# A transformer block with gated experts: weights loaded during attention, softmax sums inverted by batch, the scaling of attention outputs moved behind the gate weights, a shorter gate softmax

## The chip, the cores and the metric

The kernel is one program on one core of a Trainium2 chip. The core has five engines that run at the same time and meet at semaphores: TensorE (PE; its weight loads are listed as PEld) multiplies matrices into PSUM, VectorE (DVE) and ScalarE (ACT) work element by element, GpSimd (POOL) works on SBUF alone, and SyncE (SP) issues DMA transfers. The metric is the device time of one execution in microseconds; lower is better.

## The reference

Four batches of 1024 tokens of 256 numbers go through a block of two halves. In the first, a normalised and modulated `h` goes through 16 heads of attention with a position bias; in the second through a gate that weighs eight experts. Cut to the second half, which most of the change is about (`x` is the output of the first, `_L0_attn_ref` ends with `out @ Wout + b_out`):

```
x = x + ga * _L0_attn_ref(h, Wq, Wkv, Wout, b_out, pos_emb)
h = _layernorm(x, axis=-1) * (1 + cb) + sb
# feed-forward, x := h
gate_logits = softmax(x @ gate_w + gate_b, axis=-1)          # 8 experts
selected = (gate_logits >= 0.1).astype(x.dtype)
weights = gate_logits * selected
wsum = jnp.sum(weights, axis=-1, keepdims=True)
weights = weights / jnp.where(wsum == 0, jnp.ones_like(wsum), wsum)
for e in range(8):
    out = out + weights[:, e:e + 1] * (x @ expert_w[e] + expert_b[e])
x = x + gb * out
```

## The kernel before, in words

The program is a row of blocks, each closed by a barrier of all engines.

`prologue` (`L43`) makes the modulation, the normalised input transposed (`hT`, stored to DRAM by batch) and `gates`, the two products' factors `ga` and `gb` spread over 128 partitions. It stores `gates` to DRAM (`L107`) and waits for that store before the block ends. GpSimd also makes a table `cM` (`L120` to `L122`), which the fallback alone reads.

`near_attention` (`L218`) runs 32 pairs of heads, each in four units of 512 queries ("slots", numbered `s`). SP loads the next pair's `hT` and weights (`load_pair`), places the split parts of q and k (`place_parts`, which waits for VectorE's `lo_set`) and stores each unit's output, not yet divided by its softmax sum, to `attnT_scratch` and the sum to `sums_scratch`. The first and the last round of the loop are written out; the rounds between are one loop in the program.

`coverage` (`L1481`) counts whether the window of 192 positions missed anything and puts the count into `flag`. `fill` (`L1886`) sets constants for a fallback, and `attention` (`L840`) is that fallback over all positions: every engine loads `flag` into a register and jumps over it when the flag is zero (`guarded`, `L1461`). For these inputs the jump is taken.

`feed_forward` (`L1515`) works on 32 tiles of 128 tokens. SP first loads the sums, all weights and `gates`; VectorE inverts the sums in one operation (`L1765`), SP stores the reciprocals to DRAM and, when that store has landed, loads per tile `xr` (the residual), `aT` (attention outputs, transposed) and `rc` (the reciprocals, each row spread over 64 partitions, in two halves). Two buffers of each alternate. GpSimd scales `aT` by `rc` (`L1647`). TensorE multiplies by `Wout` into `pY` (`L1677`); VectorE adds the bias (`y`), multiplies by the gate, adds the residual (`x1`), normalises (`xn`, `L1793`); TensorE transposes `xn` (`pH`), ScalarE modulates it (`h2T`).

A slot `i` interleaves two tiles: stage 1 of tile `i` (`pY` to `xn`) and stage 2 of tile `i - 1`: gate logits `pG`, the gate softmax on VectorE with Exp on ScalarE (`L1806` to `L1819`), eight expert products `pE` on TensorE, two to a bank. The last two wait behind the transpose of the gate weights `wgt` (`L1692`), which waits for VectorE. VectorE then sums the experts weighted by `wgt` (`L1829` to `L1833`) and adds the bias part `pB`. GpSimd multiplies the sum by the gate (`L1639`), adds the residual (`res`, `L1641`) and stores. TensorE's order in a slot is: `pY`, `pG`, six products as twelve matmuls, the transpose, the last two products, `pH`, `pB`, and then the next tile's `pY`.

ScalarE needs two function tables in each slot: Sqrt for the deviation `sd` and Exp for the gate. Each change is an `ACT_TABLE_LOAD`.

On GpSimd the order is: scale tile `i + 1`, then gate and store tile `i - 1`. The scaling waits only for its inputs:

```
def scale(it, s, i):
    gp.wait_ge(in_loaded[s], 64 * (it + 1))
    gp.tensor_tensor(aT[s][:, :, :], aT[s][:, :, :], rc[s][:, :, :], ALU.mult).then_inc(a_scaled, 1)
```

Of the kernel before, what the change touches and what calls it, by code (L numbers as in the profile page):

```python
# [14 lines left out]
H, DH = 16, 64  # L15
# [27 lines left out]
def prologue(nc, x, c, wmod, hT_d, gates_d, consts):  # L43

    ident, modT, cM, spare = (consts[k] for k in ("ident", "modT", "cM", "spare"))
    with ExitStack() as ctx:
# [3 lines left out]
        gates = sb("gates_made", [128, B, 2 * D])  # L50
# [6 lines left out]
        cI = sb("cI", [128, N], I32)  # L57
# [25 lines left out]
        gates_stored = sem("a_gates_stored")  # L83
# [4 lines left out]
        def _(sp):  # L88
# [18 lines left out]
            sp.dma_start(gates_d, gates[:, :, :]).then_inc(gates_stored, 16)  # L107
            sp.wait_ge(gates_stored, 16)
# [4 lines left out]
        def _(gp):  # L113
# [104 lines left out]
def near_attention(nc, m, blk, hT_d, Wq, Wkv, attnT_d, sums_d, consts):  # L218
# [514 lines left out]
    def _(sp):  # L733
# [5 lines left out]
        def slot(it, s, g):  # L739
# [15 lines left out]
class NearBuffers:  # L755


    def __init__(self, nc, ctx):
# [26 lines left out]
        self.pO, self.pM = pb("pO"), pb("pM")  # L785

# [53 lines left out]
def attention(nc, m, blk, hT_d, Wq, Wkv, attnT_d, sums_d, consts, tag, NB, W, ZW, guard=None):  # L840
# [14 lines left out]
    ident, cM, minpos, spare = (consts[k] for k in ("ident", "cM", "minpos", "spare"))  # L855
# [17 lines left out]
    loaded = [sem("loaded_even"), sem("loaded_odd")]  # L873
# [38 lines left out]
    def load_pair(sp, n, pp):  # L912

        ge(sp, proj_mm, PJ * (n - 1))
        apart(sp, spare)
        bi, p = n // (H // 2), n % (H // 2)
        sp.dma_start(m.hTb[pp][:, :, :], hT_d[bass.ds(bi, 1)].rearrange("a p k n -> p (a k) n")).then_inc(loaded[pp], 16)
        for which, (src, off) in enumerate(((Wq, 0), (Wkv, 0), (Wkv, H * DH))):
            sp.dma_start(m.wd[pp][:, :, which, :],
                         src.rearrange("(k p) n -> p k n", p=128)[:, :, bass.ds(p * 128 + off, 128)]).then_inc(loaded[pp], 16)  # L920
# [31 lines left out]
    def pe_project(pe, n, pp, i, rows, turn):  # L952

        x, w = m.hTb[pp], m.wd[pp]
        bank_free(pe, rows, PJ * n + i)
        if i == 0:
            pe.wait_ge(loaded[pp], LD * turn)
# [382 lines left out]
    def pe_all(pe):  # L1340
        for i in range(PJ):
            pe_project(pe, 0, 0, i, 0, 1)
# [636 lines left out]
```

## Time and profile before

| | |
|---|---|
| median of 3 runs | 3364.61 us (3363.66 to 3371.13) |
| the profiled execution | 3365.57 us, of which the span 3363.9 |
| TensorE busy | 3076.8 us (91% of the span) |
| VectorE busy | 2881.5 us (86%) |
| ScalarE busy | 1761.8 us (52%) |
| GpSimd busy | 695.6 us (21%) |
| attention, to the last copy of an output | ends at 2862.4 us |
| feed-forward, first matmul | 2913.1 us |

The span is the profiler's stretch from the first to the last instruction; the execution's own time is 1.7 us longer. All positions in time below are microseconds from the start of the span. In a row of the timeline the two numbers are start and length of an operation; behind it, in brackets, stands how long the engine was idle before and which operation's end it waited for. An operation's `out<-in` names the tiles it writes and reads. Lines (`L1793`) are those of the kernel before. A row ending in x12 merges twelve neighbours.

### The profile page before, as it was taken

To read this page: it belongs to the slowest core of one execution; us is meant where nothing else is said; L and a number is where in the kernel's file an instruction comes from. 1 tells how busy PE (TensorE), PEld (TensorE's weight loads), DVE (VectorE), ACT (ScalarE), POOL (GpSimd) and SP (SyncE) were. 2 spreads that over 40 slices of the span, in tenths; PEclk is the share of its full clock that TensorE was granted. 3 is DMA by queue.
4 is the path that set the end of the run, shared out by engine and by line. 5 is a ranking of instruction groups with operands and counts; after the bars stand their busy time and mean duration, and the time that the engine had idled before them with its cause. 6 is when DMAs were issued, how large, how long until landed. Compare 5 with 4: busy or idle time off the path is not lost. (4 is left out here: it accounts for less than half of the span.)

```text
span 3363.9 us, 49949 instructions
## 1 busy us (share of the span) xinstructions
PE 3076.8 (91%) x12210; PEld 1896.5 (56%) x12210; DVE 2881.5 (86%) x5509; ACT 1761.8 (52%) x3606; POOL 695.6 (21%) x1162
## 2 busy tenths in 40 slices
PE   4699999999999999999999999999999998388888
PEld 3465555556666555566666656556655664155554
DVE  5599999999999999999999999999999997267776
ACT  1355555555555555655555555555655655033332
POOL 0122222222112122211222222221221222033332
PEclk7799999999999999999999999999999999699999
DMA  3322222222222222222222222222222220434342
GB/s 134 100 62 62 62 61 62 59 58 60 61 60 57 61 61 62 61 62 61 62 61 62 61 62 61 62 60 62 61 62 61 44 45 9 117 94 96 101 95 57
DMA packets 186710, 223.74 MB, mean 67 GB/s; under 512 B 21240, under 2 KB 122752, under 8 KB 181632
## 3 DMA queue, kind: packets, MB, share of 16 engines
q1 hardware_dynamic: 184960, 217.61, 26.3%
q0 software_dynamic: 1536, 4.20, 0.4%
q14 instruction: 193, 1.58, 0.1%
q8 instruction: 21, 0.34, 0.0%
HBM read 94.33 MB, written 26.74 MB: 36 GB/s over the span
## 5 line engine op out<-in xcount | busy, mean ns | idle before, releaser
L371 PE MATMUL n_pO<-n_pr,n_va 128*65 128x512 f32 x2048 | 1070.4, 605 | 40.7 <-ACT n_oraw L445 24.5
L439 ACT ACTIVATE n_pr<-n_pT 128x512 f32<-128x512 f32 x1024 | 607.1, 594 | 556.8 <-PE n_pT L357 426.8
L353 PE MATMUL n_pT<-n_qs,n_ks 128*128 128x512 f32 x1536 | 780.5, 589 | 0.0
L454 POOL TENSOR_TENSOR n_wX<-n_T,n_C 128x192 f32<-128x192 f32 x512 | 289.4, 565 | 2212.1 <-DVE n_T L484 1502.0
L334 PE MATMUL n_pS<-n_ks,n_qs 128*128 128x512 f32 x2048 | 588.0, 410 | 76.7 <-DMA n_ks<-n_lo 57.4
L353 PEld LDWEIGHTS n_pT<-n_qs,n_ks 128*128 128x128 f32 x1536 | 292.0, 193 | 385.5 <-issue 361.1
L334 PEld LDWEIGHTS n_pS<-n_ks,n_qs 128*128 128x128 f32 x2048 | 371.7, 193 | 158.6 <-issue 91.6
L501 DVE COPY_PREDICATED n_X<-n_low_bits,n_X 128x752 f32<-128x752 uint8 (+2 forms) x384 | 412.3, 1074 | 37.0
L371 PEld LDWEIGHTS n_pO<-n_pr,n_va 128*65 128x65 f32 x2048 | 265.6, 137 | 270.6 <-issue 126.9
L501 DVE COPY_PREDICATED n_X<-n_high_bits,n_X 128x640 f32<-128x640 uint8 (+2 forms) x384 | 375.3, 977 | 22.5 <-DVE n_X L501 16.7
L475 DVE TENSOR_REDUCE n_fmax<-n_pS 128x1 f32<-128x512 f32 x512 | 348.4, 680 | 34.8 <-PE n_pS L334 34.7
L357 PE MATMUL n_pT<-n_rb,n_onesR 128*128 128x512 f32 x768 | 303.6, 395 | 0.0
L455 POOL TENSOR_TENSOR n_vX<-n_C,n_T 128x191 f32<-128x191 f32 x512 | 288.4, 563 | 0.0
L306 PE MATMUL n_pM<-n_hTb,n_wd 128*128 128x512 f32 x512 | 244.9, 601 | 23.2 <-DMA n_wd<-in_L_attn_Wkv_dram 19.7
L382 ACT ACTIVATE n_gates<-n_pS 128x192 f32<-128x192 f32 x512 | 169.6, 331 | 183.5 <-PE n_pS L334 182.9
L463 DVE TENSOR_TENSOR_SCAN n_C<-n_gates,n_cap 128x772 f32<-128x772 f32 x128 | 225.5, 1762 | 32.9 <-issue 25.3
L477 DVE TENSOR_REDUCE n_fmax<-n_pS 128x1 f32<-128x320 f32 x512 | 246.8, 482 | 0.0
L395 ACT ACTIVATE n_U<-n_C 128x772 f32<-128x772 f32 x128 | 108.7, 849 | 261.1 <-DVE n_C L463 260.5
L529 DVE TENSOR_TENSOR_SCAN n_X<-n_wX,n_vX 128x772 f32<-128x772 f32 x128 | 226.2, 1767 | 11.5
L1695 PE MATMUL pE<-ew,h2T 128*128 128x512 f32 x512 | 234.0, 600 | 0.0
L360 PE MATMUL n_pT<-n_rb,n_onesR 128*128 128x512 f32 x256 | 204.9, 800 | 0.0
L384 ACT ACTIVATE n_zs<-n_pS 128x256 f32<-128x256 f32 x512 | 196.2, 383 | 0.0
(147 smaller groups left out, 4015.4 us busy)
## 6 DMA issues: line engine op xcount, KB each, us to landing
n_hTb<-hT_scratch SPq DMA_DIRECT2D x32, 1024.0 KB, 4.9
n_ks<-n_hi SPq DMA_DIRECT2D x256, 128.0 KB, 2.4
n_ks<-n_lo SPq DMA_DIRECT2D x256, 128.0 KB, 2.4
n_qs<-n_hi SPq DMA_DIRECT2D x128, 128.0 KB, 2.3
n_qs<-n_lo SPq DMA_DIRECT2D x128, 128.0 KB, 2.4
attnT_scratch<-n_oraw SPq DMA_DIRECT2D x128, 128.0 KB
aT<-attnT_scratch SPq DMA_DIRECT2D x32, 512.0 KB, 4.4
rc<-recip_scratch SPq DMA_DIRECT2D x64, 256.0 KB, 8.6
```

What stands on the lines that cost most here:

```text
L306: last = pe.matmul(m.pM[:, :], w[:, k, "qk".index(what), :], x[:, k, half * 512:half * 512 + 512], start=(k == 0), stop=(k == KC - 1))
L334: last = pe.matmul(m.pS[(s * NB + t) % 2][:, half * 512:half * 512 + 512], m.qs[pp][h][:, part * IW + t * 128:part * IW + (t + 1) * 128], ...
L353: pe.matmul(bank[:, 0:IW], ks[:, c * 128:(c + 1) * 128], m.qs[pp][h][:, part * IW:(part + 1) * IW], start=(j == 0), stop=False)
L357: last = pe.matmul(bank[:, 0:IW], m.onesR[:, :], m.rb[:, :], start=False, stop=True)
L371: pe.matmul(m.pO[0:DH + 1, 0:IW], m.va[pp][:, c, h, :], m.pr[c % RING][:, 0:IW], start=(c == 0), stop=(c == CHUNKS - 1)).then_inc(pv_done, 1)
L439: act.activation(m.pr[c % RING][:, 0:IW], m.pT[c % 2][:, 0:IW], ACT.Exp).then_inc(exp_done, 1)
L454: gp.tensor_tensor(wX[:, t, 0:W], T[:, t, :], C[:, t, 0:W], ALU.subtract).then_inc(w_made, 1)
L455: gp.tensor_tensor(vX[:, t, 0:W - 1], C[:, t, 1:W], T[:, t, 0:W - 1], ALU.subtract).then_inc(v_made, 1)
L475: dve.reduce_max(m.fmax[s % 2][:, t:t + 1], sl[:, 0:512], AX)
L477: dve.reduce_max(m.fmax[s % 2][:, NB + t:NB + t + 1], sl[:, 512:FAR], AX).then_inc(S_max, 1)
L501: dve.copy_predicated(X[:, :, 0:W - sh], masks[bit][:, :, 0:W - sh], X[:, :, sh:W]).then_inc(moved, 1)
L1695: last = pe.matmul(pE[q][:, :], h[:, k, :], ew[:, k, 2 * q:2 * q + 2, :].rearrange("p e n -> p (e n)"), start=(k == 0), stop=(k == KC - 1))
```

## The change

Seven edits. (1) The feed-forward's weights and `gates` get buffers that live through the whole program (`FeedForwardWeights`); SP issues the thirteen loads in the first round of attention, two to a slot, and `gates` is written there by the prologue and no longer goes through DRAM. (2) The sums are loaded, inverted and stored by batch, each as 128 partitions of 128, and the first tile's `xr` and `aT` are loaded ahead of that. (3) The scaling of tile `i` waits for the gate weights of tile `i - 2`. (4) The gate softmax takes seven VectorE steps instead of ten: sum and maximum in one (negated, and Exp undoes the sign), the sum of `sel` in its own step, the guard against zero in one. (5) `fill` reads the flag and is skipped with the fallback; the constants that nothing reads go. (6) `cM` is made there, not in the prologue. (7) To make room, the fallback loads one pair at a time and has narrower buffers.

```
 def prologue(...)
-        gates = sb("gates_made", [128, B, 2 * D])           # now w.gates, resident
...
             sp.wait_ge(gate_used, B)
-            sp.dma_start(gates_d, gates[:, :, :]).then_inc(gates_stored, 16)
-            sp.wait_ge(gates_stored, 16)
...
-            gp.iota(cI[:, :], pattern=[[-1, N]], base=N - 1, channel_multiplier=0).then_inc(consts_made, 1)
-            gp.wait_ge(consts_made, 4)
-            gp.tensor_scalar(cM[:, :], cI[:, :], MAGIC, None, ALU.add).then_inc(consts_made, 1)
 def near_attention(...): SP, slot(it, s, g)
                 load_pair(sp, 2 * it + s // UP + 2, s // UP)
+            if isinstance(it, int) and it == 0:
+                for part in range(2 * s, min(2 * s + 2, ffn.PARTS)):
+                    ffn.load(sp, part)
+class FeedForwardWeights:
+    PARTS = NE + 5
...
+    def load(self, sp, part):
+        Wout, b_out, gate_w, gate_b, expert_w, expert_b = self.sources
+        if part < NE:
+            ins = sp.dma_start(self.ew[:, :, part, :], expert_w[part].rearrange("(k p) n -> p k n", p=128))
+        elif part == NE:
+            ins = sp.dma_start(self.wo[:, :, :], Wout.rearrange("(k p) n -> p k n", p=128))
...
+        ins.then_inc(self.loaded, 16)
 def attention(...): the fallback
-    def load_pair(sp, n, pp):
-        ge(sp, proj_mm, PJ * (n - 1))
+    def load_pair(sp, n):
+        ge(sp, proj_mm, PJ * n)
...
 def feed_forward(...)
+        def batch_sums(t, b):
+            return t[b * H // 2:(b + 1) * H // 2].rearrange("p h (c f) -> (p h c) f", f=128)
 SP:
-            sp.dma_start(sums[:, :], sums_d.rearrange("p h n -> (p h) n")).then_inc(sums_loaded, 16)
-            sp.dma_start(wo[:, :, :], Wout.rearrange("(k p) n -> p k n", p=128)).then_inc(w_loaded, 16)
-            for e in range(NE):
-                sp.dma_start(ew[:, :, e, :], expert_w[e].rearrange("(k p) n -> p k n", p=128)).then_inc(w_loaded, 16)
...
-            sp.dma_start(recip_d.rearrange("p h n -> (p h) n"), sums[:, :]).then_inc(recip_stored, 16)
-            sp.wait_ge(recip_stored, 16)
...
+            for b in range(B):
+                sp.dma_start(sums[:, b, :], batch_sums(sums_d, b)).then_inc(sums_loaded, 16)
+            load(0, 0)
+            for b in range(B):
+                sp.wait_ge(recip_made, b + 1)
+                sp.dma_start(batch_sums(recip_d, b), sums[:, b, :]).then_inc(recip_stored[min(b, 1)], 16)
+            sp.wait_ge(recip_stored[0], 16)
+            load_recips(0, 0)
+            load(1, 1)
+            sp.wait_ge(recip_stored[1], 16 * (B - 1))
+            load_recips(1, 1)
...
 GpSimd, scale(it, s, i):
                 gp.wait_ge(in_loaded[s], 64 * (it + 1))
+                ge(gp, w_made, i - 1)
 ScalarE, exponentials(i):
-                act.activation(ex[:, :], lg[:, :], ACT.Exp, accum_out=sm[:, :]).then_inc(ex_out, 1)
+                act.activation(ex[:, :], lg[:, :], ACT.Exp, scale=-1.0, bias=mx[:, 0:1], accum_out=sm[:, :]).then_inc(ex_out, 1)
 VectorE:
-            dve.wait_ge(sums_loaded, 16)
-            dve.reciprocal(sums[:, :], sums[:, :]).then_inc(recip_made, 1)
+            dve.wait_ge(sums_loaded, 16 * B)
+            for b in range(B):
+                dve.reciprocal(sums[:, b, :], sums[:, b, :]).then_inc(recip_made, 1)
...
-                link(dve.tensor_tensor(lg[:, :], pG[:, 0:NE], gb[:, :], ALU.add))
-                link(dve.reduce_max(mx[:, :], lg[:, :], AX))
-                dve.tensor_scalar(lg[:, :], lg[:, :], mx[:, 0:1], None, ALU.subtract).then_inc(ex_in, 1)
+                apart(dve, spare)
+                dve.tensor_tensor_reduce(lg[:, :], pG[:, 0:NE], gb[:, :], -1.0, -LOWEST, ALU.add, ALU.min, mx[:, :]).then_inc(ex_in, 1)
...
-                link(dve.scalar_tensor_tensor(sel[:, :], pr[:, :], THRESHOLD, pr[:, :], ALU.is_ge, ALU.mult))
-                link(dve.reduce_sum(ws[:, :], sel[:, :], AX))
-                link(dve.tensor_scalar(z0[:, :], ws[:, :], 0.0, None, ALU.is_equal))
-                link(dve.tensor_tensor(ws[:, :], ws[:, :], z0[:, :], ALU.add))
+                link(dve.scalar_tensor_tensor(sel[:, :], pr[:, :], THRESHOLD, pr[:, :], ALU.is_ge, ALU.mult, accum_out=ws[:, :]))
+                link(dve.scalar_tensor_tensor(ws[:, :], ws[:, :], 0.0, ws[:, :], ALU.is_equal, ALU.add))
 def fill(nc, m, pos_emb, consts, guard): on SP, GpSimd and VectorE
+            need = dve.value_load(guard[0:1, 0:1], min_val=0, max_val=128)
+            with dve.If(need != 0):
...
-            link(dve.tensor_copy(m.identR[:, :], consts["ident"][:, :]))
-            link(dve.tensor_scalar(m.nf[0][:, :, :], consts["ident"][:, :].unsqueeze(1).broadcast_to([128, 4, 128]), 0.0, None, ALU.mult))
```

What this moves on the engines, first on GpSimd in the loop of the feed-forward (`p_in_odd` says that a tile's inputs have landed, `p_w` counts gate weights made, `p_acc_summed` finished expert sums). Before:

```order
L1647 TENSOR_TENSOR aT<-aT,rc 128x1024 [waits p_in_odd]
L1635 REGISTER_ALU
L35 ISA [waits p_acc_summed]
L1639 ISA [waits p_stored_odd]
L1639 TENSOR_TENSOR acc<-acc,gates 128x256
L1641 TENSOR_TENSOR res<-acc,x_1 128x256 [waits p_gated]
```

And in the changed kernel:

```order
L35 REGISTER_ALU [waits p_in_odd]
L1669 TENSOR_TENSOR aT<-aT,rc 128x1024 [waits p_w]
L35 ISA [waits p_acc_summed]
L1660 ISA [waits p_stored_odd]
L1660 TENSOR_TENSOR acc<-acc,w_gates 128x256
L1662 TENSOR_TENSOR res<-acc,x_1 128x256 [waits p_gated]
```

The order of the operations stays; the scaling got a second wait, for `wgt` of the slot it stands in.

On VectorE, the gate softmax between `xn` and the first expert sum, without the register steps at its start (`p_ex_out` says that Exp is done, `p_chain` counts VectorE's own steps). Before, up to the sum of `sel`, behind which two steps on `z` (`L1815`, `L1816`), the reciprocal and `wgt` follow:

```order
L1806 TENSOR_TENSOR lg<-pG,gb 128x8 [waits p_gate,p_norm]
L1803 ISA
L1807 TENSOR_REDUCE mx<-lg 128x1 [waits p_chain]
L1803 REGISTER_ALU
L1808 TENSOR_SCALAR lg<-lg,mx 128x8 [waits p_chain]
L1810 RECIPROCAL rsm<-sm 128x1 [waits p_ex_out]
L1803 REGISTER_ALU
L1811 TENSOR_SCALAR prg<-ex,rsm 128x8 [waits p_chain]
L1803 REGISTER_ALU
L1813 SCALAR_TENSOR_TENSOR sel<-prg 128x8 [waits p_chain]
L1803 REGISTER_ALU
L1814 TENSOR_REDUCE ws<-sel 128x1 [waits p_chain]
```

And in the changed kernel the whole of it up to the reciprocal of the weights' sum:

```order
L1830 ISA lg,mx<-pG,w_gb 128x8 [waits p_norm,p_gate]
L1830 ISA mx 128x1
L1832 RECIPROCAL rsm<-sm 128x1 [waits p_ex_out]
L1826 ISA
L1833 TENSOR_SCALAR prg<-ex,rsm 128x8 [waits p_chain]
L1826 REGISTER_ALU
L1835 SCALAR_TENSOR_TENSOR sel,ws<-prg 128x8 [waits p_chain]
L1826 REGISTER_ALU
L1836 SCALAR_TENSOR_TENSOR ws<-ws 128x1 [waits p_chain]
L1826 REGISTER_ALU
L1837 RECIPROCAL rws<-ws 128x1 [waits p_chain]
```

The fused reduce is two rows: the step itself and the read of its accumulator into `mx`.

On SP, the entry of the feed-forward. Before:

```order
L1597 DMA sums<-sums_scratch 64x1024
L1598 DMA wo<-in_L_attn_Wout_dram 128x8x256
L1600 DMA ew<-in_L_ffn_expert_w_dram 128x2x256 x8
L1602 DMA gw<-in_L_ffn_gate_w_dram 128x2x8
L1603 DMA bo<-in_L_attn_b_out_dram 128x256
L1604 DMA gb<-in_L_ffn_gate_b_dram 128x8
L1605 DMA eb<-in_L_ffn_expert_b_dram 8x256
L1606 DMA gates<-gates_scratch 128x2048
L1608 DMA recip_scratch<-sums 64x1024 [waits p_recip_made]
L1616 DMA xr<-in_L_attn_x_dram 128x256 [waits p_recip_stored]
L1617 DMA aT<-attnT_scratch 128x8x128
L1622 DMA rc<-recip_scratch 64x8x128 x2
```

And in the changed kernel:

```order
L1637 DMA sums<-sums_scratch 128x128 x4
L1622 DMA xr<-in_L_attn_x_dram 128x256
L1623 DMA aT<-attnT_scratch 128x8x128
L1641 DMA recip_scratch<-sums 128x128 [waits p_recip_made] x4
L1631 DMA rc<-recip_scratch 64x8x128 [waits p_recip_stored_first]
L1631 DMA rc<-recip_scratch 64x8x128
L1622 DMA xr<-in_L_attn_x_dram 128x256
```

The weights are gone from in front of the reciprocals' store, and `xr` and `aT` of the first tile no longer stand behind it.

## Rows read from the trace of the kernel before

**Rows 1.** Windows: length; PE, PEld, DVE, ACT, POOL busy; clock, DMA share, GB/s.

```profile
2956.00:3118.00 162.00, 144.85 (x493) 83.33 (x492) 115.62 (x325) 50.70 (x97) 52.68 (x48) 1.00 0.42 98
```

**Rows 2.** Instructions by line, 2952 to 3330 us: busy, mean ns, idle before.

```profile
L1692 PE MATMUL pG<-ident,wgt 128*8 128x128 f32 x28 | 7.6, 273 | 40.2 <-DVE wgt L1819 40.2
```

**Rows 3.** Timeline, one slot, TensorE: start, us, operation, idle before.

```profile
3108.59 5.40 PE L1695 MATMUL pE<-ew,h2T 128*128 128x512 f32 x12
3115.36 0.27 PE L1692 MATMUL pG<-ident,wgt 128*8 128x128 f32 x1 [1.38 <-DVE wgt L1819]
...
3118.12 0.48 PE L1677 MATMUL pY<-wo,aT 128*128 128x256 f32 x1
```

**Rows 4.** Timeline of the same slot, VectorE.

```profile
3108.42 0.42 DVE L1778 TENSOR_TENSOR y<-pY,bo 128x256 f32<-128x256 f32 x1 [1.60 <-PE pY L1677]
...
3111.33 1.27 DVE L1793 TENSOR_SCALAR xn<-x,mv,rstd 128x256 f32<-128x256 f32 x1
...
3113.63 0.16 DVE L1810 RECIPROCAL rsm<-sm 128x1 f32<-128x1 f32 x1 [0.37 <-ACT ex L1741]
...
3114.29 0.16 DVE L1814 TENSOR_REDUCE ws<-sel 128x1 f32<-128x8 f32 x1
3114.49 0.15 DVE L1815 TENSOR_SCALAR z<-ws 128x1 f32<-128x1 f32 x1
...
3115.07 0.23 DVE L1819 TENSOR_SCALAR wgt<-sel,rws 128x8 f32<-128x8 f32 x1
```

**Rows 5.** Timeline of the same slot, GpSimd.

```profile
3108.07 0.72 POOL L1641 TENSOR_TENSOR res<-acc,x 128x256 f32<-128x256 f32 x1
...
3110.07 2.36 POOL L1647 TENSOR_TENSOR aT<-aT,rc 128x1024 f32<-128x1024 f32 x1
```

**Rows 6.** Timeline, VectorE in the last slot, where nothing is scaled.

```profile
3340.79 0.41 DVE L1793 TENSOR_SCALAR xn<-x,mv,rstd 128x256 f32<-128x256 f32 x1
```

**Rows 7.** Timeline of the same slot as Rows 3, ScalarE.

```profile
3111.11 1.28 ACT L1741 ACT_TABLE_LOAD   x1
3113.30 0.21 ACT L1741 ACTIVATE ex<-lg 128x8 f32<-128x8 f32 x1 [0.90 <-DVE lg L1808]
```

**Rows 8.** Chain of waits, entry of the feed-forward: start, us, what.

```profile
2877.67 0.50 SPq L1597
...
2898.64 11.92 DMA rc<-recip_scratch
...
2913.12 6.07 PE pY L1677 x16
```

**Rows 9.** Timeline, VectorE: the reciprocal of the sums.

```profile
2881.13 6.54 DVE L1765 RECIPROCAL sums<-sums 64x1024 f32<-64x1024 f32 x1 [3.34 <-DMA sums<-sums_scratch]
```

**Rows 10.** Instructions of one line each: two barriers, then the guard's jump.

```profile
L1493 SPq EVENT_SEMAPHORE  x1: 17/17/17, 2866.5 to 2866.5; - x1
...
L1886 SPq EVENT_SEMAPHORE  x1: 17/17/17, 2872.2 to 2872.2; - x1
...
L1467 PEldq COMPARE_BRANCH  x1: 3342/3342/3342, 2873.3 to 2873.3; - x1
```

**Rows 11.** Waits of the SP queue, 0 to 90 us: in total, times, longest.

```profile
SPq L46 <- DMA gates_scratch<-gates_made: 2.4, 1, 2.4
```

**Rows 12.** Timeline, VectorE in the attention loop: the fused reduce.

```profile
2701.09 0.08 DVE L537 DVE_READ_ACCUMULATOR2_ANT n_zmax<- 128x1 f32 x1
```

**Rows 13.** Page, DMA issues: KB each, median us to landing.

```profile
aT<-attnT_scratch SPq DMA_DIRECT2D x32, 512.0 KB, 4.4
rc<-recip_scratch SPq DMA_DIRECT2D x64, 256.0 KB, 8.6
```

**Rows 14.** Waits of the SP queue, 112 to 250 us.

```profile
SPq L288 <- DVE n_lo L507: 33.0, 3, 24.0
```

**Rows 15.** Timeline, GpSimd beside a VectorE copy_predicated.

```profile
2834.96 1.33 POOL L454 TENSOR_TENSOR n_wX<-n_T,n_C 128x192 f32<-128x192 f32 x1 [2.03 <-DVE n_X L501]
```

**Rows 16.** Page, costliest groups: the same GpSimd operation over its 512 instances.

```profile
L454 POOL TENSOR_TENSOR n_wX<-n_T,n_C 128x192 f32<-128x192 f32 x512 | 289.4, 565 | 2212.1 <-DVE n_T L484 1502.0
```

More of the change, by code:

```diff
@@ L40, in apart, with prologue @@
     eng.sem_inc(spare)
-def prologue(nc, x, c, wmod, hT_d, gates_d, consts):
-    ident, modT, cM, spare = (consts[k] for k in ("ident", "modT", "cM", "spare"))
+def prologue(nc, x, c, wmod, hT_d, gates, consts):
+    ident, modT, spare = (consts[k] for k in ("ident", "modT", "spare"))
     with ExitStack() as ctx:
@@ L950, in bank_free, with pe_project @@
         ge(pe, proj_set, uses)
-    def pe_project(pe, n, pp, i, rows, turn):
-        x, w = m.hTb[pp], m.wd[pp]
+    def pe_project(pe, n, pp, i, rows):
+        x, w = m.hTb, m.wd
         bank_free(pe, rows, PJ * n + i)
         if i == 0:
-            pe.wait_ge(loaded[pp], LD * turn)
+            pe.wait_ge(loaded, LD * (n + 1))
         what, half = USES[i]
@@ L1625, in load @@
                                  ).then_inc(in_loaded[par], 16)
-            def slot(it, s, i):
-                load(i, s)
-            run(sp, slot)
+            for b in range(B):
[9 more added lines that the diff above has]
+            load_recips(1, 1)
+            with sp.Fori(1, NT // 2) as it:
+                for s in range(2):
+                    load(2 * it + s, s)
+                    load_recips(2 * it + s, s)
         @block.gpsimd
@@ L1876, in __init__ @@
         self.zmax, self.mcol = sb("zmax", [128, 8]), sb("mcol", [128, 8])
-        self.pr = [sb(f"pr{i}", [128, 512]) for i in range(RING)]
-        self.oraw = two("oraw", [DH + 1, 512])
+        self.pr = [sb(f"pr{i}", [128, 128]) for i in range(RING)]
+        self.oraw = two("oraw", [DH + 1, 128])
+        self.cM = sb("cM", [128, N])
         self.minus_magic = sb("minus_magic", [128, 1])
@@ L1894, in _ @@
         def _(sp):
-            for half in range(2):
-                sp.dma_start(pos[half * DH:(half + 1) * DH, :], pos_emb).then_inc(loaded, 16)
-            sp.wait_ge(loaded, 32)
+            need = sp.value_load(guard[0:1, 0:1], min_val=0, max_val=128)
+            with sp.If(need != 0):
+                for half in range(2):
+                    sp.dma_start(pos[half * DH:(half + 1) * DH, :], pos_emb).then_inc(loaded, 16)
+                sp.wait_ge(loaded, 32)
+        @block.gpsimd
+        def _(gp):
+            need = gp.value_load(guard[0:1, 0:1], min_val=0, max_val=128)
+            with gp.If(need != 0):
+                steps = m.X[0][:, :].bitcast(I32)
+                gp.iota(steps, pattern=[[-1, N]], base=N - 1, channel_multiplier=0).then_inc(counted, 1)
+                gp.wait_ge(counted, 1)
+                gp.tensor_scalar(m.cM[:, :], steps, MAGIC, None, ALU.add).then_inc(counted, 1)
+                gp.wait_ge(counted, 2)
@@ new lines, in _, with link @@
+            with dve.If(need != 0):
+                done = [0]
+                def link(ins):
+                    done[0] += 1
+                    ins.then_inc(filled, 1)
+                    dve.wait_ge(filled, done[0])
+                link(dve.memset(consts["minpos"][:, :], CAP + 1.0))
+                link(dve.memset(m.minus_magic[:, :], -MAGIC))
+                dve.wait_ge(loaded, 32)
+                link(dve.tensor_scalar(m.pos[:, :], pos[:, ::-1], float(DH) ** 0.5, None, ALU.mult))
+                for p in range(2):
+                    link(dve.memset(m.va[p][:, :, :, DH:DH + 1], 1.0))
+                    for h in range(2):
+                        link(dve.memset(m.DR[p][h][:, :, 0:1], 0.0))
```

117 lines of the change are left out of this document (50 added, 67 removed).

## Prediction

> **What bounds the kernel now.** I read the windows first. The attention loop is the bulk of the span and keeps its code, so the change can act on the prologue, on the passage from attention to feed-forward, and on the 32 slots of the feed-forward. In those slots TensorE is busy 144.9 of 162.0 us at full clock (2.4 GHz) [rows 1]. The list by line says where the rest goes: over 28 slots TensorE sat 40.2 us idle before the transpose of the gate weights (`L1692`), 1.44 us each, and VectorE's `wgt` ended each wait [rows 2].
>
> One slot shows the chain behind it. TensorE's first twelve expert products start at 3108.59; the transpose starts at 3115.36 after 1.38 us of idle, and the next tile's `pY` follows 2.76 us behind it [rows 3]. VectorE makes `xn` in 1.27 us and ends `wgt` at 3115.30 [rows 4]. GpSimd's scaling of `aT` runs from 3110.07 to 3112.43 [rows 5], and `xn`, begun at 3111.33, ends just behind it, at 3112.60. In the last slot, where nothing is scaled, the same `xn` takes 0.41 us [rows 6]. So the scaling holds `xn` up by 0.86 us. ScalarE loads the table of Exp until 3112.39 and then waits for VectorE until 3113.30 [rows 7]: a slack of 0.91 us that binds as soon as VectorE is faster.
>
> The passage: the chain of waits begins the feed-forward at 2877.67 with the load of the sums and reaches the first `pY` at 2913.12, 35.45 us later, 11.92 of them for the landing of the first `rc` [rows 8]; between them lies a reciprocal of 6.54 us [rows 9]. Before that, the fallback's fill lies between barriers at 2866.5 and 2872.2, and the fallback itself is jumped in 3.34 us [rows 10]. In the prologue SP waits 2.4 us longer for the store of the gates than for anything else [rows 11].
>
> **The change, part by part.**
>
> *Scaling beside the expert sums.* `xn` loses 0.86 us. The moved scaling then starts behind `wgt` and has to end before `pY`, 2.76 us after the transpose [rows 3]; it takes 2.36 [rows 5], which leaves 0.4 us for two hand-overs. I take that as enough. Behind it in GpSimd's queue stand the two gating steps and the store, which wait for the sums anyway. Whether the sums (input in PSUM, accumulator in SBUF) and the scaling disturb each other no row shows. The nearest is `y`, with the same two sources: 0.42 us [rows 4], although GpSimd's `res` ran from 3108.07 to 3108.79 beside it [rows 5]. I take nothing; the ends are below.
>
> *Softmax in seven steps.* Three steps before Exp become one fused reduce and its accumulator read. From the end of `xn` to Exp the three took 0.70 us (3112.60 to 3113.30). With `xn` over at 3111.74, even the old steps would be done at 3112.44, and ScalarE's table is there only at 3112.39 [rows 7]: so Exp starts at about 3112.41, 0.89 us earlier, whatever the fused pair saves, and this half of the softmax is worth next to nothing. Behind Exp every step counts. The sum of `sel` (0.20 us from start to start) becomes an accumulator read, which took 0.08 in attention [rows 12], and one of the two steps on `z` (0.15 and a gap of 0.04, as behind `ws`) goes [rows 4]. From `rsm` to the end of `wgt` that is 1.67 - 0.12 - 0.19 = 1.36 us. `wgt` ends at 3112.41 + 0.33 + 1.36 = 3114.10, 1.20 us earlier than 3115.30. All of that is TensorE's idle time, which averages 1.44: 28 slots x 1.20 = 33.6 us. In two of the four slots outside, the same stall of `xn` or of `y` stands too; I add 3.6, the rate of three slots. Together 37. The ends: 26, if the moved scaling ends 0.4 us late, and 44, if all idle time before the transpose goes.
>
> The Trainium skill, "ScalarE: Activation LUTs", section "What ACT_TABLE_LOAD costs", puts about 1380 ns of drain behind the 1283 ns of a load, 2.66 us in all. By that Exp could not start before 3113.77, and this part would be worth 10 us instead of 37. The trace disagrees: Exp ran 2.19 us after the start of the load [rows 7].
>
> *Entry of the feed-forward.* The weights no longer stand in SP's queue, and `x` and `aT` of tile 0 go out before the reciprocals. From the load of the sums as zero: the fourth load is issued at 1.65 (0.50 and a gap each [rows 8]); landing as the single one did, 3.46 after issue [rows 8, 9], it is there at 5.1. Each quarter's reciprocal is 6.54 / 1024 x 128 = 0.82 us [rows 9], the fourth ends at 8.4, its store is issued by 8.9, and `rc` follows; its second half, an issue later, starts at 9.5. Its landing takes 8.6 us by the median, but there behind the tile's `aT`, of equal size together, which takes 4.4 [rows 13]; here `aT` is long there, and I take 7. With 2.36 us of scaling and 0.1 to hand over, `pY` starts at 19.0: a gain of 16 us. The ends: 11.5, if `rc` takes the 11.92 us of the first tile [rows 8], and 19, if it lands like `aT`. Before, the second tile's transfers followed as closely.
>
> *Guarded fill.* From 2866.5 to 2872.2 it costs 5.7 us. Now each engine reads the flag and jumps: the same steps took 1.1 us before the jump over the fallback (2872.2 to 2873.3 [rows 10]), and some 0.4 go to jump and barrier. Gain 4.2. This jump passes only a dozen instructions, so I don't charge it the 3.34 us; with them the gain is 0.9. The Trainium skill, "Runtime: NRT & Kernel Launch", section "Instruction fetch mechanics", says that a taken branch to a target outside the loaded window has to fetch it first; by that the answer hangs on where the fill's end lies, and the sum would be 3.3 us smaller in the bad case. The trace agrees as far as it goes: the long jump took 3.34 us.
>
> *Prologue.* The gates stay in SBUF, and the wait of 2.4 us goes; GpSimd's two steps for `cM` ended long before. Gain 2.4.
>
> *Weights loaded in attention.* SP issues the thirteen loads in the first seven slots, two to a slot, ahead of placements for which it waits for VectorE: one such line alone waited 33.0 us there in three waits, up to 24.0 [rows 14]. Two issues of some 0.5 us, as the load of the sums took [rows 8], fit. Cost 0; without that cover, 13 x 0.5 = 6.5 us.
>
> *The sum*, against the profiled execution's own 3365.57 us (span 3363.9): 37 + 16 + 4.2 + 2.4 = 59.6, so 3306.0. The median of the three runs is 0.96 below the profiled one, so I forecast **3305 us**.
>
> **The rivals.**
>
> *TensorE is the bound.* Exp isn't held by its table, or the softmax is shorter than I think, and all 1.44 us go. For: TensorE alone then sets the slot. Against: the load of Exp's table stands between the root and Exp in every slot [rows 7]. 28 x 0.24 = 7 more: 3298.
>
> *The scaling is late.* With 0.4 us for two hand-overs, 0.5 us too much makes `pY` wait in each slot: 28 x 0.5 = 14, so 3319. For: the thin margin. Against: `res` beside `y` is not longer.
>
> *The entry pays more.* The jump costs 3.3 us and `rc` lands as slowly as in the first tile (4.5): 3313.
>
> *The table holds Exp where it is.* If Exp stays 2.19 us behind the start of its load, only the 1.67 - 1.36 = 0.31 us behind it counts: 31 x 0.31 = 10 instead of 37, so 3332. Against: its idle time there ended with VectorE, not with the load [rows 7].
>
> *Slower than before.* GpSimd's scaling can't run beside the sums, because VectorE holds the path to SBUF they share. For: beside a copy_predicated, a GpSimd step took 1.33 us [rows 15], against a mean of 0.565 [rows 16]. If the scaling stretches alike, to 5.6 us, it ends 2.8 us late in each slot: 28 x 2.8 = 78, so 3383. It decides from 59.6 / 28 = 2.1 us late on. Against: copy_predicated has two sources in SBUF, the sums one; and `y` beside `res`.
>
> **How the numbers follow.** The forecast 0.61 (its own range 3296 to 3314), TensorE the bound 0.09, scaling late 0.13, entry 0.10, table 0.03, slower 0.04. The three runs before differ by 7.5 us, and about 0.2% (7 us) is what a measurement of this kernel tells from no change. The range 3291 to 3324 holds the forecast, the rival below it and the two nearest above, and leaves out the last two and the edges of the others. Only the last rival isn't faster; a little is left for a stretch that just eats the gain: faster 0.95, same 0.01, slower 0.04.
>
> **What would show it.** Right: in the slots `xn` at 0.41 us; Exp right behind its table load; TensorE's idle time before the transpose 0.2 to 0.3 us; scaling 2.4 us long and over before `pY`; slots 1.2 us shorter; the first `pY` some 19 us behind the load of the sums; barriers around the fill 1.5 us apart. Wrong: idle time of TensorE before `pY` for `aT`, expert sums that take longer than before, or attention units that start later than those before.

## The result and the profile after

The changed kernel takes 3308.96 us, the median of four runs (3306.95 to 3310.19); the kernel before took 3367.87 beside it, the median of four (3363.66 to 3371.56). The ratio is 0.9832, with a 95% interval of 0.982 to 0.9844: 53 to 61 us less. The forecast was 3305.

The two profiled executions have spans of 3363.9 and 3307.9 us. The 56.0 us between them, stage by stage, each number the difference of two positions in a trace:

| stage | before | after | gained |
|---|---|---|---|
| start to the first load of attention | 82.34 | 80.79 | 1.55 |
| from there to the last copy of an output | 2780.04 | 2782.64 | -2.60 |
| from there to the feed-forward's first issue | 15.29 | 10.89 | 4.40 |
| from there to the first `pY` | 35.45 | 23.25 | 12.20 |
| from there to the end | 450.79 | 410.37 | 40.42 |

The slots come first, as in [rows 1] and [rows 2]. The windows view (length; PE, PEld, DVE, ACT, POOL busy; clock, DMA share, GB/s):

```profile
2920.00:3092.00 172.00, 169.09 (x576) 97.19 (x575) 112.48 (x351) 60.55 (x112) 61.41 (x57) 1.00 0.43 107
```

The list by line, 2920 to 3270 us, for the transpose of the gate weights (`L1714` now) and for VectorE's and GpSimd's steps beside it:

```profile
L1714 PE MATMUL pG<-ident,wgt 128*8 128x128 f32 x28 | 7.6, 273 | 5.8 <-DVE wgt L1839 5.8
...
L1849 DVE TENSOR_SCALAR acc<-pE,wgt 128x256 f32<-128x256 f32 x28 | 13.5, 484 | 5.2 <-DVE wgt L1839 3.2
...
L1669 POOL TENSOR_TENSOR aT<-aT,rc 128x1024 f32<-128x1024 f32 x29 | 68.0, 2345 | 131.5 <-DVE wgt L1839 131.5
```

TensorE is busy 98% of the slots, where it was 89% [rows 1]. Its idle time before the transpose fell from 1.44 us [rows 2] to 5.8 / 28 = 0.21. The scaling takes 2.345 us beside the sums, and the first of the eight sums 484 ns, the others 483 and 484, as before: neither stretches the other.

One slot on four engines, as in [rows 3 to 5] and [rows 7]. TensorE, VectorE, GpSimd, ScalarE:

```profile
3103.67 0.27 PE L1714 MATMUL pG<-ident,wgt 128*8 128x128 f32 x1 [0.21 <-DVE wgt L1839]
...
3106.44 3.72 PE L1699 MATMUL pY<-w_wo,aT 128*128 128x256 f32 x16
```

```profile
3100.82 0.41 DVE L1816 TENSOR_SCALAR xn<-x,mv,rstd 128x256 f32<-128x256 f32 x1
3101.44 0.17 DVE L1830 CUSTOM_DVE_ANT_0 lg<-pG,w_gb 128x8 f32<-128x8 f32 x1 [0.21 <-DVE xn L1816]
3101.53 0.08 DVE L1830 DVE_READ_ACCUMULATOR2_ANT mx<- 128x1 f32 x1
3102.32 0.16 DVE L1832 RECIPROCAL rsm<-sm 128x1 f32<-128x1 f32 x1 [0.71 <-ACT ex L1763]
...
3103.39 0.23 DVE L1839 TENSOR_SCALAR wgt<-sel,rws 128x8 f32<-128x8 f32 x1
```

```profile
3103.71 2.35 POOL L1669 TENSOR_TENSOR aT<-aT,rc 128x1024 f32<-128x1024 f32 x1 [4.16 <-DVE wgt L1839]
```

```profile
3100.60 1.28 ACT L1763 ACT_TABLE_LOAD   x1
3101.90 0.30 ACT L1763 ACTIVATE ex<-lg,mx 128x8 f32<-128x8 f32 x1
```

Read them in the order of the chain. `xn` takes 0.41 us, as it did alone [rows 6]. Its fused successor has `mx` ready at 3101.61, but the table of Exp is loaded only at 3101.88, and Exp starts 0.02 us later, with no idle time in brackets: the table is what it waited for. `wgt` ends at 3103.62, the transpose follows at once, the scaling beside it ends at 3106.06, 0.38 us before `pY` starts. TensorE's weight load for `pY` stands idle for 0.33 us first, as it did before the change, so the scaling holds nothing up. The next slot begins 12.29 us after this one; before it was 13.5.

The passage, as in [rows 8]: the chain of waits at the entry of the feed-forward.

```profile
2874.31 0.37 SPq L1637
...
2874.74 2.05 SPq L1637
...
2876.84 0.42 SPq L1637
...
2877.30 2.01 DMA sums<-sums_scratch
...
2879.33 3.40 DVE sums L1788 x4
...
2883.12 0.71 SPq L1631
...
2883.88 11.13 DMA rc<-recip_scratch
...
2895.08 2.35 POOL aT L1669
...
2897.56 2.47 PE pY L1699 x5
```

The store of the reciprocals is gone from it. In the kernel before, the same view had:

```profile
2887.93 9.04 DMA recip_scratch<-sums
```

The landing of `rc` is not gone: 11.13 us, where it was 11.92 [rows 8].

The barriers ahead of and behind the fill, GpSimd's jump between them, and TensorE's and GpSimd's jumps over the fallback, as in [rows 10], with GpSimd's next step behind the latter:

```profile
L1518 SPq EVENT_SEMAPHORE  x1: 17/17/17, 2867.6 to 2867.6; - x1
...
L1922 POOLq COMPARE_BRANCH  x1: 50/50/50, 2868.4 to 2868.4; - x1
...
L1903 SPq EVENT_SEMAPHORE  x1: 17/17/17, 2869.0 to 2869.0; - x1
...
L1492 PEldq COMPARE_BRANCH  x1: 3607/3607/3607, 2870.0 to 2870.0; - x1
...
L1492 POOLq COMPARE_BRANCH  x1: 45/45/45, 2869.6 to 2869.6; - x1
...
L1979 POOLq DRAIN  x1: 109/109/109, 2873.6 to 2873.6; - x1
```

The fill costs 1.4 us instead of 5.7. The jump over the fallback still takes its time: 3.61 us in TensorE's row of the branch itself, and on GpSimd, whose row has 0.05, 4.0 us until its next step.

### The profile page after: what moved, and what is told of

The parts are those of the page before. It is cut to its first block and busy times, and to the rows that moved or that the text cites. A ratio compares the mean times of both kernels' runs of the same rounds, so it can differ in the third digit from the quotient of the medians.

```text
span 3307.9 us, 49769 instructions
## 1 busy us (share of the span) xinstructions
PE 3078.2 (93%) x12210; PEld 1898.4 (57%) x12210; DVE 2825.0 (85%) x5435; ACT 1765.1 (53%) x3606; POOL 691.3 (21%) x1160
## 5 line engine op out<-in xcount | busy, mean ns | idle before, releaser
L520 DVE TENSOR_TENSOR_SCAN n_X<-n_wX,n_vX 128x772 f32<-128x772 f32 x128 | 226.1, 1767 | 11.5
L1717 PE MATMUL pE<-w_ew,h2T 128*128 128x512 f32 x512 | 232.9, 598 | 0.0
```

What stands on the lines that cost most here:

```text
L1717: last = pe.matmul(pE[q][:, :], h[:, k, :], ew[:, k, 2 * q:2 * q + 2, :].rearrange("p e n -> p (e n)"), start=(k == 0), stop=(k == KC - 1))
```

## The experiments

Each was run on the chip. Times are medians of four runs, where no other number is named, and the feed-forward is read from the traces; the changed kernel's steady slots take 12.28 to 12.30 us.

**The steps before Exp, as they were.**

```
-    dve.tensor_tensor_reduce(lg, pG, gb, -1.0, -LOWEST, ALU.add, ALU.min, mx).then_inc(ex_in, 1)
+    link(dve.tensor_tensor(lg, pG, gb, ALU.add)); link(dve.reduce_max(mx, lg, AX))
+    dve.tensor_scalar(lg, lg, mx, None, ALU.subtract).then_inc(ex_in, 1)
```

> The changed kernel with the three old steps before Exp (sum, maximum, subtraction), the rest as changed. Theory, the table of Exp binds: from the end of xn the old steps took 0.70 us, the fused pair takes 0.38, and the table is loaded 0.65 us after the end of xn; so Exp moves by no more than 0.05 to 0.1 us, slots of 12.34 to 12.39 instead of 12.29, 2 to 3 us in all. Rival, every VectorE step in front of the transpose counts: Exp moves by 0.32 us, slots of 12.6, about 10 us in all.

Slots of 12.37 us, 3309.62 in all. ScalarE in one slot:

```profile
3109.88 1.28 ACT L1763 ACT_TABLE_LOAD   x1
3111.34 0.21 ACT L1763 ACTIVATE ex<-lg 128x8 f32<-128x8 f32 x1 [0.17 <-DVE lg L1832]
```

With the old steps ScalarE waits 0.17 us for `lg` behind its table, where it waited for nothing, and yet the slot is only 0.08 us longer, not 0.32. The other 0.09 come back in Exp itself: it takes 0.21 us here and 0.30 in the changed kernel, where it takes `mx` as a bias to undo the sign. So the first half of the shorter softmax is worth next to nothing for two reasons: the table load runs beside most of it, and the fused form makes Exp longer. The 12.37 us lie within the expected range, but Exp's start, counted from the end of the load, moved by 0.16 us and not by 0.05 to 0.1.

**The steps behind Exp, as they were.**

```
-    link(dve.scalar_tensor_tensor(sel, pr, THRESHOLD, pr, ALU.is_ge, ALU.mult, accum_out=ws))
-    link(dve.scalar_tensor_tensor(ws, ws, 0.0, ws, ALU.is_equal, ALU.add))
+    (sel, reduce_sum, is_equal into z0, add: four steps)
```

> The changed kernel with the old four steps between prg and the reciprocal of the weights' sum (sel, its sum, two for the guard), the rest as changed. Theory: behind Exp each step counts; 0.31 us more, idle time before the transpose 0.52 instead of 0.21, slots of 12.60, 9 to 10 us in all. Rival, TensorE's own work bounds the slot and hides it: slots of 12.3, nothing.

Slots of 12.67 us, 3320.90 in all. TensorE's transpose over 27 slots:

```profile
L1715 PE MATMUL pG<-ident,wgt 128*8 128x128 f32 x27 | 7.4, 273 | 15.9 <-DVE wgt L1842 15.9
```

0.59 us of idle time instead of 0.21: all 0.38 us of the longer steps stand there. 31 x 0.38 = 11.8, and the time rose by 11.9. The expectation had 0.31, because it charged the sum of `sel` with an accumulator read; in the changed kernel the next step starts 0.21 us behind `sel`, as it did without the sum (0.20).

**The scaling early again.**

```
     gp.wait_ge(in_loaded[s], 64 * (it + 1))
-    ge(gp, w_made, i - 1)
```

> The changed kernel without the second wait of the scaling, so that GpSimd scales as soon as the inputs are there, as before the change. Theory: xn takes 1.27 us again, ends 0.86 us later and Exp starts 0.59 us later (0.27 of slack to the table were there): slots of 12.9, 18 us in all; all 0.9 of it if the fused step is held up too. Rival, the stall of xn is no matter of the scaling: xn stays at 0.41 and slots at 12.29.

Slots of 12.9 and 13.0 us in turn, 3331.14 in all. VectorE and ScalarE in one slot:

```profile
3109.33 1.27 DVE L1815 TENSOR_SCALAR xn<-x,mv,rstd 128x256 f32<-128x256 f32 x1
```

```profile
3109.11 1.28 ACT L1762 ACT_TABLE_LOAD   x1
3111.01 0.30 ACT L1762 ACTIVATE ex<-lg,mx 128x8 f32<-128x8 f32 x1 [0.62 <-DVE mx L1829]
```

`xn` is back at 1.27 us, and Exp starts 0.62 us behind the table instead of 0.02. Of the 0.86 us that the scaling takes from `xn`, 0.27 vanish in the slack of the table. The total rose by 22.2 us, more than the 18 expected, in part since the first slots lose more: the second takes 17.10 us instead of 13.79. There the scaling starts late, with the landing of `rc`, and covers the whole of `xn`, which takes 2.56 us.

**Without the root.** ScalarE's function for the deviation is replaced.

```
-    act.activation(sd, mv[:, 1:2], ACT.Sqrt, bias=eps)
+    act.activation(sd, mv[:, 1:2], ACT.Identity, bias=eps)
```

> The changed kernel with the root of the variance left out (ScalarE passes the variance plus eps on unrooted), so that ScalarE never leaves the table of Exp in the feed-forward. Theory, Exp's table is what the transpose waits for now: without it Exp can start at the end of the fused pair, 0.27 us earlier, more than the 0.21 us of idle time left in front of the transpose, so that time goes and the slots take 12.08, 6 us less in all. Rival, the 0.21 us is the hand-over from VectorE to TensorE and stays: slots of 12.29.

Slots of 12.05 us, 3300.73 in all:

```profile
L1714 PE MATMUL pG<-ident,wgt 128*8 128x128 f32 x29 | 7.9, 273 | 0.0
```

No idle time before the transpose is left: the 0.21 us were the table's. (This kernel leaves out the root, so its output is not the block's.)

**The gates stored and waited for in the prologue.**

```
     sp.wait_ge(gate_used, B)
+    sp.dma_start(gates_d, gates).then_inc(gates_stored, 16)
+    sp.wait_ge(gates_stored, 16)
```

> The changed kernel with the store of the gates to DRAM and the wait for it put back into the prologue. Prediction's term: the prologue ends 2.4 us later (first load of the attention near 83 us instead of 80.8) and the last copy of an output comes 2.4 us later. Rival: the start moves by 2.4 us or less, but attention's pairs vary by 1.7 us each with the granted clock (those with a low stretch take 85.5, those without 83.9), and the total shows nothing beyond 3 us of either sign.

3311.98 us; its interval (0.9825 to 0.9858) overlaps that of the changed kernel. The first load of attention is issued at 82.31 us, as before the change (82.34), 1.52 later than in the changed kernel. The wait itself costs its 2.45 us: from the last store of `hT` to the next block's first load SP takes 6.81 us here (70.55 to 77.36) and 4.36 in the changed kernel (71.48 to 75.84), whose own last store of `hT` came 0.9 us later. But TensorE's first groups of projections show where such a lead can go, here and, second, in the changed kernel:

```profile
88.81 3.37 PE L300 MATMUL n_pM<-n_hTb,n_wd 128*128 128x512 f32 x4 [19.09 <-DMA n_wd<-in_L_attn_Wkv_dram]
93.35 1.98 PE L300 MATMUL n_pM<-n_hTb,n_wd 128*128 128x512 f32 x4 [1.18 <-ACT n_hi L414]
96.51 1.98 PE L300 MATMUL n_pM<-n_hTb,n_wd 128*128 128x512 f32 x4 [1.18 <-ACT n_hi L414]
```

```profile
87.83 3.78 PE L297 MATMUL n_pM<-n_hTb,n_wd 128*128 128x512 f32 x4 [17.20 <-DMA n_wd<-in_L_attn_Wkv_dram]
92.79 3.61 PE L297 MATMUL n_pM<-n_hTb,n_wd 128*128 128x512 f32 x4 [1.18 <-ACT n_hi L411]
97.58 1.98 PE L297 MATMUL n_pM<-n_hTb,n_wd 128*128 128x512 f32 x4 [1.18 <-ACT n_hi L411]
```

The changed kernel starts 0.98 us earlier and is 1.07 later by the third group: its second group still ran close to half the clock (granted 0.54 over its 3.61 us, where the other's had 1.00 over 1.98). Whether what the prologue saves reaches the end is not settled by these runs.

**The weights in the last round of attention.**

```
-    if isinstance(it, int) and it == 0:
+    if isinstance(it, int) and it == nbody - 1:
         for part in ...: ffn.load(sp, part)
```

> The changed kernel with the thirteen loads of the weights in the last round of attention instead of the first. In the trace of the changed kernel attention stood 3.5 us ahead of the old one after one pair and 1.5 us behind it after five. Theory A, the loads in SP's queue hold up the placements of the first round: the fifth pair ends 3 to 5 us earlier than in the changed kernel (before 519), and the last copy of an output by as much, before 2860.5. Theory B, the pairs vary by themselves from run to run: no such shift beyond 1 to 2 us of either sign.

3308.04 us, 0.9 less than the changed kernel and inside its spread. The position meant in the expectation, the copy of the fifth pair's first output, is 519.2 us here and 521.4 in the changed kernel's trace; the last copy comes at 2856.4 and 2863.4. By itself that looks like theory A. But the ten traces with the weights in the first round have the fifth pair anywhere from 516.4 to 523.1 us and the last copy from 2853.8 to 2865.1, and the version below that has no weights in attention at all has them at 522.3 and 2866.5. The loads cost nothing that stands out from this spread.

**The weights at the entry of the feed-forward.**

```
     for b in range(B): sp.dma_start(sums[:, b, :], batch_sums(sums_d, b))
+    for part in range(w.PARTS): w.load(sp, part)
     load(0, 0)
```

> The changed kernel with the thirteen loads of the weights and constants moved from the first round of attention to the entry of the feed-forward, behind the four loads of the sums. Theory, the entry's gain is the weights' going out of the queue: the thirteen issues keep SP until some 12 us after the first issue, the reciprocals' stores land behind 2.4 MB of weights (in the kernel before the store took 9.04 us there), rc follows: first pY 33 to 37 us after the first issue, as before the change, 11 to 14 us more than the changed kernel. Rival, the gain is the inversion by batch: the store waits for its quarter only, first pY some 26 us after the first issue. Attention ends within its own spread (2853.8 to 2865.1 us so far) either way.

3318.26 us. The chain of waits at the entry:

```profile
2890.43 5.71 DMA recip_scratch<-sums
...
2896.91 10.78 DMA rc<-recip_scratch
...
2910.25 6.72 PE pY L1698 x16
```

The first `pY` comes 32.97 us after the first issue, 9.7 later than in the changed kernel. The store, issued 13.2 us after the first issue, waits 5.71 us behind the weights (by the list of issues 8 x 256 KB and 1024 KB, 3.1 MB, not the 2.4 of the expectation). Most of the entry's gain is the weights' going out of the queue, and inversion by batch alone keeps little: 2.5 us against the first trace of the kernel before, 0.9 against its second (below).

**The first `rc` from old data, and the second tile held back.** What keeps `rc` at 11 us was asked twice:

```
-    sp.dma_start(rc[par][...], recip_d...)
+    sp.dma_start(rc[par][...], (sums_d if i is tile 0 else recip_d)...)
```

> The changed kernel in which the first tile's rc is read from the sums as attention stored them, long ago, instead of from the reciprocals stored just before (the first tile's scaling is wrong by that; waits and sizes stay). In the changed kernel its two halves landed 11.1 us after the second issue, the first half at 80 packets a microsecond, where later tiles' halves move 162 together. Theory A, reading back what has just been stored is slow: landing after 6 to 8 us, the first pY 3 to 5 us earlier. Theory B, it is slow for another reason (the traffic of the second tile behind it, or the start of the queue): 10.5 to 11.5 us as before.

It landed in 10.93 us, within the 10.8 to 11.3 of the other traces with this order of loads: not the reading back (one run, 3309.49 us; its output is not the block's).

```
     load_recips(0, 0)
+    sp.wait_ge(in_loaded[0], 64)
     load(1, 1)
```

> The changed kernel in which SP issues the second tile's loads only when the first tile's have landed. What was read back made no difference to the landing of the first rc (10.9 us when it read the old sums). Theory B1, the second tile's loads, issued within a microsecond behind it, share the queue with rc: alone it lands 6 to 8 us after its second issue and the first pY starts 3 to 5 us earlier (18 to 20 us behind the first issue instead of 22.3 to 23.3); the second tile comes later by as much and the first slot grows. Theory B2, the queue is slow at its start whatever follows: 10.5 to 11.5 us again.

```profile
2873.54 9.32 DMA rc<-recip_scratch
...
2882.93 2.35 POOL aT L1670
...
2885.42 5.39 PE pY L1700 x16
```

9.32 us, between the two theories: the second tile's traffic takes 1.8 us of the 11.13. What is left is what later tiles take. The scaling waits for the second half of `rc`, while the 8.4 us is a median over both halves. The view by tile gives the least, median and most of the two halves; for the fourth tile of this trace, the first half and then the second land after

```profile
DMA to landing us min/median/max: 7.9/8.8/9.7
```

and for the first tile after 8.6 and 9.3. Second halves of later tiles land after 7.2 to 9.8 us here, 9.1 in the median. So the queue is not slow at its start, and that `aT` is long there in the first tile saves nothing. The first `pY` came 21.0 us after the first issue; from there to the end it took 410.51 us, as long as in the changed kernel (410.37). 3304.53 us in all.

**The first batch inverted in attention.** SP loads the first batch's sums in the last round, VectorE inverts them, SP stores them back.

```
+    (last round)  s == 1: sp.dma_start(first_sums, first(sums_d))
+                  s == 3: dve.reciprocal(first_sums, first_sums)
+                  s == 5: sp.dma_start(first(recip_d), first_sums)
 (entry)  load(0, 0); load_recips(0, 0); load(1, 1); load_recips(1, 1)
+         then sums, reciprocals and stores of batches 1 to 3
```

> The changed kernel with the first batch's sums loaded, inverted and stored back in the last round of attention (the fallback, which would have to do it again, leaves that out), so that the feed-forward starts with the loads of its first two tiles and the other three batches' sums follow. From the first issue: x, aT and rc issued within 2.5 us; landing behind aT 8.4 us after issue as in later tiles, scaling 2.34: first pY some 13 us after the first issue instead of 23.25, 10 us less, and at most 1 us lost to the reciprocal in attention: 3299 to 3300. Rival, the slow landing has to do with the entry itself: 11 us for rc, first pY after 16 us, 7 us less.

3308.70 us, no gain in the total, though from the first issue to the end the trace has 429.8 us instead of 433.6. The first `pY` came at 16.77 us, as the rival said, but VectorE stood in front of its first `y` for the other batches' sums, whose loads waited in SP's queue behind the second tile:

```profile
2896.52 2.58 DVE L1800 RECIPROCAL sums<-sums 128x128 f32<-128x128 f32 x3 [21.73 <-DMA sums<-sums_scratch]
```

With those loads ahead of the second tile, and the second tile held back:

> As the kernel with the first batch's sums inverted in attention (the fallback, which would have to do it again, leaves that out), but the other three batches' sums are loaded ahead of the second tile, and the second tile's loads wait until the first tile's have landed. The version before it reached its first pY 16.8 us after the first issue, and VectorE then stood behind the other batches' sums until 24 us. With rc alone behind aT as in later tiles (8.4 us): first pY 13 us after the first issue, no wait of VectorE, 8 to 10 us less than the changed kernel: 3299 to 3301. If rc takes 11 us whatever follows: first pY after 16 us, 5 to 7 us less: 3302 to 3304.

```profile
2873.86 0.37 SPq L1635
...
2876.72 9.14 DMA rc<-recip_scratch
...
2888.41 3.75 PE pY L1712 x8
```

The first `pY` comes 14.55 us after the first issue, between the two expectations, with `rc` landing as in later tiles (9.14 us). From that issue to the end it takes 425.5 us against 433.6 in the changed kernel: 8.1 less. In all 3301.51 us, ratio 0.9813 (0.9794 to 0.9831) to the kernel before. It has the lowest median here of the versions that compute the whole block for these inputs, though its interval overlaps that of the changed kernel.

**The kernel before, a second time.**

> The kernel before once more, for a second trace of its attention. In nine traces of kernels with the same attention its length from the first to the last copy of an output lay between 2677.8 and 2688.3 us. If pairs vary with the granted clock alone, this one lies in that range too and away from the 2683.0 of the first trace by up to 5 us; the feed-forward's part, from its first issue, takes 486.2 us again within 0.5.

Its attention took 2681.35 us, its feed-forward 486.75: the spread lies in attention. Within the feed-forward, however, this trace divides otherwise: 33.8 us from the first issue to the first `pY` and 453.0 from there to the end, where the first trace had 35.45 and 450.79. The gains of the entry and of the slots are each known to some 2 us only, their sum better. Two windows over attention, from 180 to 2850 us, of the version without the root and of the one with the second tile held back:

```profile
180.00:2850.00 2670.00, 2572.18 (x10453) 1595.88 (x10453) 2458.19 (x4376) 1569.42 (x3234) 537.48 (x1000) 0.98 0.23 59
```

```profile
180.00:2850.00 2670.00, 2573.36 (x10487) 1593.58 (x10486) 2456.27 (x4374) 1572.57 (x3243) 537.53 (x1000) 0.99 0.23 59
```

The same code took 2688.3 us from first to last copy at a mean granted clock of 0.98, and 2677.7 at 0.99.

## Why the prediction was right, and where its terms were off

The sum was 59.6 us. The medians lie 58.9 apart, the two traces 56.0. Of the 4 us by which the measured time lies above the forecast, 3.3 are the kernel before: 3364.61 us in the three runs that the forecast was tied to, 3367.87 beside the changed kernel, and 3366.2 to 3367.9 as the median of each later group of runs. The range held it. That the sum came so close is in part luck: the slots gave 3.4 us more than their term, the entry 3.8 less.

*The slots: 37 forecast, 40.4 measured.* The step in the steady slots came out at 13.50 - 12.29 = 1.21 us, 1.20 forecast. The mechanism is the one forecast: Exp starts 3.99 us behind the start of `y`, where it was 4.88, and that is the 0.89 worked out. That the sum is right to the hundredth is luck: Exp itself became longer, 0.30 us where it took 0.21 [rows 7], which the forecast left out, and from `rsm` to the end of `wgt` 0.37 us went (1.67 to 1.30) instead of 0.31. Put back one at a time, the scaling is worth 0.66 us a slot, the steps behind Exp 0.38, those before it 0.08. That is 1.12 together; the parts share the slack of the table and need not add up to 1.21.

What was short is the term for the slots outside, 3.6 us: they gave 40.4 - 28 x 1.21 = 6.5. The second slot alone fell from 17.77 to 13.79 us. In the kernel before, its scaling started with the late landing of `rc` and covered `xn` whole:

```profile
2932.72 2.24 DVE L1793 TENSOR_SCALAR xn<-x,mv,rstd 128x256 f32<-128x256 f32 x1
```

In the changed kernel this `xn` takes 0.41 us too. It is the forecast's stall of `xn`, at more than the rate of a steady slot.

*The table of Exp.* That Exp would start right behind its table was the step on which the 1.20 rested; Exp starts 0.02 us behind the load, with `mx` ready 0.27 us before the load's end, and without the table change the idle time is 0.0. The Trainium skill, "ScalarE: Activation LUTs", section "What ACT_TABLE_LOAD costs", puts a drain of about 1380 ns behind the load; here there is none. The rival that rests on it, 10 us, is out.

*The scaling beside the sums* costs nothing on either engine. It ends 0.38 us before `pY`; the forecast had 0.4 us less two hand-overs. The rivals "late" and "slower than before" fall with that.

*TensorE as the bound* was 7 us away, and the run without the root shows these 7 us: 28 x (12.29 - 12.05) = 6.7.

*The entry: 16 forecast, 12.2 measured.* The mis-sized term is the landing of `rc`: 7 us were taken, and it took 11.13. Everything ahead of it came out as forecast, the second half of `rc` being issued at 9.57 us instead of 9.5, though by two errors that cancel: the second load of the sums took 2.05 us to issue, not 0.5, and the fourth landed 2.0 us after its issue, not 3.46. Three things were wrong in the 7. The median of 8.6 that it started from is one over both halves, and the second half, for which the scaling waits, takes 9.2 in the median. That `aT` is long there saves nothing. And the second tile's loads right behind it add 1.8 us, which later tiles, with the next loads some 10 us behind, do not pay. That the reciprocals had just been stored costs nothing. The lower end of the range (11.5) rested on the first tile's own 11.92 us [rows 8], and that was the better row. The rival "the entry pays more" had this half right; its other half, the jump, was not.

*The fill: 4.2 forecast, 4.3 measured* (5.7 less 1.4). The jump over it took next to no time: GpSimd's next step starts at 2868.6 us, 0.2 behind its branch, where behind its branch over the fallback it starts after 4.0. By the Trainium skill, "Runtime: NRT & Kernel Launch", section "Instruction fetch mechanics", a taken branch beyond the loaded window must fetch first. The trace agrees: behind the long jump (2869.5 to 2874.2 us) the two instruction queues moved 6 packets, behind the short one (2867.6 to 2869.2) none.

*The prologue: 2.4 forecast.* The wait that went is worth 2.45 us, from the last store of `hT` to the next block. The first load of attention came 1.55 us earlier in the one pair of traces, 1.52 against the version that waits for the store; over all traces it is issued at 79.5 to 81.6 us without the wait and at 82.3 to 82.7 with it. What of it reaches the end is less than the spread of attention, 2677.7 to 2688.3 us over fourteen traces. That the weights in attention cost nothing was right within this spread.

## What to carry to other kernels

An engine that works in SBUF beside another is worth placing by what it does to the other's steps: one GpSimd step moved behind a wait gave 0.66 us in each slot, because `xn`, with source and result in SBUF, stretched from 0.41 to 1.27 us beside it and the sums from PSUM did not. Before you shorten a chain, look for what runs beside it and for what the shorter form costs elsewhere: the fused step in front of Exp, beside its table load, gave 0.08 us, two steps fewer behind it 0.38. And size a transfer by the one that is waited for and by what is issued right behind it: a median over the two halves of `rc` said 8.4 us, the half that the scaling waits for takes 9.2, and the first tile's, with the next tile's loads behind it, 11.1.

## What the runs showed of the hardware that was not expected

- `rc` lands no sooner when the `aT` ahead of it is long there, and later when loads follow at once. From the issue of its second half the first tile's takes 10.8 to 11.9 us in the twelve traces with the second tile's loads right behind it, whatever it reads, and 9.1 and 9.3 in the two without; from the third tile on it takes 7.7 to 10.0 in the changed kernel, right behind `aT`.
- The second DMA that SP issues after the jump over the fallback took 2.05 us to issue in the changed kernel, where the next of its kind took 0.42 (the chain at the entry, above), and 1.3 to 2.05 in the others that load the sums in quarters.
- Attention, on code that is all but the same, differs by up to 10 us from trace to trace. Its pairs take 85.5 or 83.9 us; most of the long ones show a stretch at half the clock (1.2 GHz), some do not:

```profile
1034.30:1119.90 85.60, 82.71 (x336) 51.39 (x336) 78.95 (x142) 50.61 (x106) 17.05 (x32) 0.98 0.24 60
1205.10:1289.00 83.90, 81.09 (x336) 50.63 (x336) 78.71 (x142) 50.69 (x105) 17.07 (x32) 1.00 0.24 61
1289.00:1374.50 85.50, 82.11 (x336) 50.40 (x336) 78.46 (x141) 49.77 (x106) 17.06 (x32) 1.00 0.24 61
```

These are three pairs of the changed kernel (the windows view again): the first has a low stretch (granted clock 0.50 from 1042 to 1044 us) and takes 85.6 us, the second none and 83.9, the third none that the records show and 85.5. A change worth less than some 5 us has to be read from its stage, not from the total.
